# Attention and gated FFN layer: weighing the values in two halves of the queries, a fourth slot for projections, shorter products of zeros

## The chip, the cores and the metric

The kernel runs on one core of a Trainium2 chip. The core has TensorE (matrix products into PSUM, 8 banks of 128 x 512 fp32), VectorE, ScalarE, GpSimd (which does not see PSUM) and SyncE, which here only issues DMAs. The metric is the device time of one execution in microseconds (us), as the median of several runs.

## The reference

One transformer layer with conditioning: B = 2, S = 1024, D = 256, 16 heads of 16, hidden width 1024, all fp32.

```python
xn = _modulate(_layernorm(x, ln1_w, ln1_b), *split(t_emb @ wt_attn + bt_attn))
q, k, v = (xn @ wq + bq), (xn @ wk + bk), (xn @ wv + bv)      # by head
attn = softmax(einsum('bhqd,bhkd->bhqk', q, k) / sqrt(hd))
x = x + (einsum('bhqk,bhkd->bhqd', attn, v) @ wo + bo)
xn = _modulate(_layernorm(x, ln2_w, ln2_b), *split(t_emb @ wt_ffn + bt_ffn))
h = gelu(xn @ w1 + b1)
out = x + (h @ w2 + b2)
```

## The kernel before, in words

Attention is worked in 16 head pairs (PAIRS; two heads of one batch entry), each in 8 steps (TB) of 128 keys: 128 steps. One loop index s counts them; it runs from -13 to 127, and three things of different age go on in one turn s:

- **maxima** of unit s + 13 (LEAD = 13): four products M (score_max, L683) of 128 queries with 512 keys each, for two heads and two sides. VectorE takes the maximum of each of the four banks (tile_max, L946).
- **exponentials** of step s + 2 (AHEAD = 2): four products E (score_exp, L695) of 128 keys with 512 queries; the row that holds the maxima is a 49th row of the operand, so that the product comes out with the maximum subtracted. ScalarE takes the exponential of each bank into one of three buffers probs (exponentials, L798).
- **PV** of step s (weigh_values, L712): four products of V's 17 columns (16 and a column of ones, which gives the sums) with probs, each in its own quarter of the columns of PSUM bank 7. They accumulate over the eight steps of a pair. They are fp32: one instruction in the code is two in the trace, a first and a second pass.

M and E products use 48 and 49 of 64 rows, one head in the upper and one in the lower half of the array, so that an M and the E beside it run together: this is called a pair of products. Before, a turn s is written M E M E PV M E M E, and behind it the turn's other work (side_work): projections Q, K, V of a later block, transposes (T, A, N, turn, out), the output projection O, the first products H of the FFN. "turn" transposes a head pair's maxima so that they can be stored as a row (store_max, on SyncE's queue); "out" transposes a head pair's weighted values, which ScalarE has copied from bank 7 to out_t (L843); VectorE divides by the sums (L968, L971).

The seven other PSUM banks go round: a planner (plan) walks through the program with costs of its own, gives each product the bank that it expects to be free first, and so fixes for which earlier reading each product waits (bank_free): an M waits for the VectorE or ScalarE reading that emptied its bank, an E likewise.

A Q or K projection goes from PSUM through a slot of full (ScalarE, L781), and is split there into two parts of lower precision (parts) by VectorE or GpSimd (split, L464 and L466). A slot may be written again when the projection FULLS = 3 places earlier has been split. GpSimd's first split of the second block waits until the loads of head pairs 1 to 3 have read parts (split_block).

The turns -13 to -1 are the run-up. Where such a turn has no other work, TensorE multiplies zeros into bank 7 (zero_sums, L544), one product of 512 columns.

## Time and profile before

| | us |
|---|---|
| three runs, median (lowest to highest) | 530.13 (527.17 to 531.13) |
| profiled execution | 529.1 |
| its span, first to last instruction | 527.3 |
| TensorE busy | 512.8 |
| VectorE busy | 412.8 |
| ScalarE busy | 333.1 |

The span is the time from the first to the last instruction of the profiled execution; what lies around it belongs to the time as well. Busy times are unions over the span. The run-up ends at about 66 us, the attention steps at about 424 us, the rest is the FFN.

### The profile page before, as it was taken

The page shows a single profiled execution, that of the slowest core. Times are in us where ns is not written, and L with a number is a line of the kernel's source. Part 1 is how long each engine was busy: PE and PEld are TensorE (multiplying, and loading weights), DVE is VectorE, ACT ScalarE, POOL GpSimd, SP SyncE. Part 2 cuts the span into 40 slices and gives each one's busy share as a digit, 9 for nine tenths or more (in the row PEclk, how much of TensorE's full clock was granted, in tenths as well). Part 3 has the DMA queues.
Part 4 walks back from the last instruction along what each step waited for, and adds up shares of the span by engine and source line. Part 5 has one row for each costly group of instructions (what it writes and reads, how often), then busy time and mean ns, then how long its engine had stood idle before and what let it go on. Part 6 is the DMA issues. An engine that isn't in the chain of part 4 may idle for free.

```text
span 527.3 us, 8265 instructions
## 1 busy us (share of the span) xinstructions
PE 512.8 (97%) x3066; PEld 258.3 (49%) x3066; DVE 412.8 (78%) x771; ACT 333.1 (63%) x616; POOL 113.5 (22%) x111
## 2 busy tenths in 40 slices
PE   8999899999999999999999999999999999999997
PEld 4564433333334333333334443334333369898987
DVE  7369789999998899999888999999992039375271
ACT  2341278787887878788777768888788861322140
POOL 3042996000001340000220005660000001650000
PEclk9899899999999999999999999999999999999999
DMA  8268500431403044042204314040000000101011
GB/s 262 68 98 126 188 1 2 62 44 18 61 12 51 1 62 62 1 61 30 33 2 62 44 17 59 3 61 2 1 1 2 0 2 1 40 1 40 1 41 40
DMA packets 12554, 21.90 MB, mean 42 GB/s; under 512 B 2274, under 2 KB 8964, under 8 KB 12036
## 3 DMA queue, kind: packets, MB, share of 16 engines
q1 hardware_dynamic: 11564, 20.14, 22.7%
q10 hardware_dynamic: 952, 1.25, 0.8%
q8 instruction: 24, 0.39, 0.3%
q14 instruction: 14, 0.11, 0.1%
HBM read 6.57 MB, written 2.10 MB: 16 GB/s over the span
## 4 chain that ended last, share of the span: by engine, by line
PE 86%; ACT 4%; SPq 3%; DMA 3%; DVE 2%; issue 1%; ACTq 0%; POOL 0%; POOLq 0%
PE psum L712 23%; PE psum L675 20%; PE psum L683 19%; PE psum L695 12%; SPq L355 3%; PE psum L642 3%; ACT probs L798 3%; PE psum L624 2%; PE psum L611 2%; DVE neg_half L946 1%; PE psum L594 1%; DMA stack<-parts 1%; DMA attn<-in_L_cond_wt_attn 1%; PE psum L544 1%; ACT out_t L843 1%
## 5 line engine op out<-in xcount | busy, mean ns | idle before, releaser
L946 DVE TENSOR_REDUCE neg_half<-psum 128x1 f32<-128x512 f32 x512 | 320.3, 683 | 27.4 <-PE psum L683 22.9
L798 ACT ACTIVATE probs<-psum 128x512 f32<-128x512 f32 x512 | 269.3, 604 | 73.2 <-PE psum L695 72.9
L695 PE MATMUL psum<-stack 49*128 49x512 f32 x512 | 184.2, 451 | 1.6 <-ACT probs L798 0.2
L683 PE MATMUL psum<-stack 48*128 48x512 f32 x512 | 169.1, 438 | 3.3 <-ACT probs L798 3.2
L683 PEld LDWEIGHTS psum<-stack 48*128 48x128 f32 x512 | 78.9, 185 | 135.1 <-ACT probs L798 72.8
L712 PE MATMUL psum<-probs,v_sb 128*17 128x512 f32 x1024 | 134.7, 598 | 0.3 <-ACT probs L798 0.2
L695 PEld LDWEIGHTS psum<-stack 49*128 49x128 f32 x512 | 78.7, 184 | 35.6 <-ACT probs L798 29.3
L806 ACT ACTIVATE hid_full<-psum,cols 128x512 f32<-128x512 f32 x32 | 21.7, 688 | 50.7 <-PE psum L675 50.7
L675 PE MATMUL psum<-w_high,stack 128*128 128x256 f32 x256 | 46.9, 283 | 0.0
L464 POOL CAST parts<-full 128x512 fp32r<-128x512 f32 x12 | 7.3, 610 | 175.3 <-DMA stack<-parts 149.1
L675 PE MATMUL psum<-xn_of,w_high 128*128 128x512 f32 x128 | 41.0, 402 | 0.0
L675 PEld LDWEIGHTS psum<-w_high,stack 128*128 128x128 f32 x256 | 40.2, 192 | 0.2
L675 PE MATMUL psum<-w_low,stack 128*128 128x256 f32 x128 | 36.2, 283 | 0.0
L712 PEld LDWEIGHTS psum<-probs,v_sb 128*17 128x17 f32 x1024 | 17.0, 95 | 37.9 <-ACT probs L798 21.7
L485 POOL TENSOR_SCALAR std<-mean_var 128x8 f32<-128x8 f32 x2 | 0.6, 291 | 135.8 <-DVE mean_var L990 135.8
L982 DVE TENSOR_TENSOR x_sb<-psum,x_sb 128x256 f32<-128x256 f32 x16 | 6.0, 424 | 29.9 <-PE psum L675 29.9
L675 PEld LDWEIGHTS psum<-xn_of,w_high 128*128 128x128 f32 x128 | 23.5, 188 | 5.4 <-issue 0.2
L1018 DVE TENSOR_TENSOR stack<-hid_full,stack 128x512 fp32r<-128x512 f32 x32 | 24.8, 775 | 1.1
L675 PE MATMUL psum<-xn_of,w_low 128*128 128x512 f32 x64 | 25.3, 395 | 0.0
L968 DVE RECIPROCAL rsum<-psum 128x16 f32<-128x16 f32 x16 | 4.0, 249 | 26.8 <-PE psum L624 26.8
L675 PEld LDWEIGHTS psum<-w_low,stack 128*128 128x128 f32 x128 | 24.5, 192 | 0.2
L781 ACT ACTIVATE full<-psum,cols 128x512 f32<-128x512 f32 x16 | 11.0, 687 | 19.0 <-PE psum L594 10.8
(87 smaller groups left out, 401.8 us busy)
## 6 DMA issues: line engine op xcount, KB each, us to landing
stack<-parts SPq DMA_DIRECT2D x90, 128.0 KB, 4.5
w_sb<-in_L_cond_w SPq DMA_DIRECT2D x2, 1024.0 KB, 9.3
out_dram<-x_sb SPq DMA_DIRECT2D x8, 256.0 KB, 2.2
x_sb<-in_x SPq DMA_DIRECT2D x3, 512.0 KB, 7.5
stack<-parts SPq DMA_DIRECT2D x9, 64.0 KB, 2.4
x_sb<-in_x ACTq DMA_DIRECT2D x1, 512.0 KB, 3.5
attn<-in_L_cond_wt_attn ACTq DMA_DIRECT2D x1, 512.0 KB, 7.0
attn<-in_L_cond_wt_ffn SPq DMA_DIRECT2D x1, 512.0 KB, 8.2
```

Source lines behind the costliest of these rows:

```text
L355: engine.dma_start(stack[row:row + HD, slot:slot + 2, tokens].bitcast(F32), parts[p0:p0 + HD, q_part:3 + k_part:2 + k_part - q_part, token ...
L611: last = nc.tensor.matmul(to[:, piece * D:(piece + 1) * D], xn_t[:, k, token:token + P], wv_sb[:, k, :], start=(k == 0), stop=(k == DC - 1))
L642: last = nc.tensor.matmul(to[:, piece * D:(piece + 1) * D], attn_t[:, tg % 2, k, at:at + P], wo_sb[:, k, :], start=(k == 0), stop=(k == DC ...
L675: mm = nc.tensor.matmul(to, w[a], act[b], start=first and i == 0, stop=last and i == 2)
L683: nc.tensor.matmul(psum[:, bank["M", unit, side, h], :], stack_side(p, h, KS, 0)[:, qc * P:(qc + 1) * P], stack_side(p, h, KS, 1)[:, side ...
L695: nc.tensor.matmul(psum[:, bank["E", step, j], :], stack_side(p, h, KS + 1, 1)[:, kc * P:(kc + 1) * P], queries[:, half, :, :], start=True ...
L712: last = nc.tensor.matmul(psum[32 * j:32 * j + VW, PV_BANK, :], v_sb[:, b, kc, c * (H // DC) + head + j % 2, :], probs[:, step % PROBS, j, :],
L781: nc.scalar.activation(full[:, n % FULLS, :], src, ACT.Identity, bias=cols[:, col:col + 1]).then_inc(act_done, 1)
L798: nc.scalar.activation(probs[:, step % PROBS, j, :], psum[:, bank["E", step, j], :], ACT.Exp, scale=SCALE).then_inc(act_done, 1)
L806: nc.scalar.activation(hid_full[:, n % 4, :], psum[:, bank["H", tg, f], :], ACT.Gelu, bias=cols[:, B1 + f:B1 + f + 1]).then_inc(hid_full_r ...
L946: nc.vector.tensor_reduce(neg_half[:, p % 2, side, TB * h + qc:TB * h + qc + 1], psum[:, bank["M", unit, side, h], :], axis=AX_X, op=ALU.m ...
L1018: nc.vector.tensor_tensor(hid_low[:, f, :], hid_full[:, n % 4, :], hid_high[:, f, :], ALU.subtract).then_inc(hid_ready, 1)
```

## The change

Five things. A step that is no first step of a pair, has no projection, output projection or such transposes beside it and lies ahead of step 115 weighs its values in two halves of the queries (in_halves): the first half behind two pairs of products, the second behind all four. Elsewhere PV stays whole, at its old place, or, in the first step of a pair that follows a halved step, at the end of the step. ScalarE's copy of the sums moves behind the first exponential of the next step where the last step is halved (sums_after, take_sums). The turn transposes leave side_work for a place of their own at the end of the step. full gets a fourth slot (the statistics buffer bn shrinks to half for its room), and the last K projection of the second block, the T transposes and the V projections behind it come two turns earlier. The turns -2 and -1 hold two products of zeros of 256 columns each in place of one of 512; two of the turns before have one of 512.

```diff
-    FULLS = 3
+    FULLS = 4
...
-        for p in range(PAIRS):
-            spread(TB * (p + 1) - LEAD, 1, pieces(("turn", p, 0)))
-            if p + 1 < PAIRS:
-                spread(TB * (p + 1), 1, pieces(("out", p, 0)))
+        for p in range(PAIRS - 1):
+            spread(TB * (p + 1), 1, pieces(("out", p, 0)))
+
+        turned_in = {TB * (p + 1) - LEAD: ("turn", p, 0) for p in range(PAIRS)}
         spread(-LEAD, 2, pieces(("Q", 1, 1), ("T", 2, 0), ("T", 2, 1), ("V", 2, 0), ("V", 2, 1)))
-
-        spread(-LEAD + 6, 2, pieces(("K", 1, 1), ("T", 3, 0), ("T", 3, 1), ("V", 3, 0), ("V", 3, 1)))
+        spread(-LEAD + 4, 2, pieces(("K", 1, 1), ("T", 3, 0), ("T", 3, 1), ("V", 3, 0), ("V", 3, 1)))
...
+        def in_halves(s):
+
+
+            return s % TB != 0 and not any(piece[0] in "QKOAN" for piece in side_work[s]) and s + LEAD < STEPS
+
+
+        sums_after = {}
+        for p in range(PAIRS - 1):
+            last_step = TB * p + TB - 1
+            sums_after.update({last_step + 1: (p, 1)} if in_halves(last_step) else {last_step: (p, 2)})
+
...
+            fill = []
+            if s < 0:
+                weighing = []
+                if scores:
+                    fill = [(2, 256), (4, 256)]
+                elif not side_work[s] and s not in turned_in:
+                    fill = [(4, 512)]
+            elif s % TB == 0:
+                weighing = [(2 if s and not in_halves(s - 1) else 4, slice(0, 512))]
+            elif in_halves(s):
+                weighing = [(2, slice(0, 256)), (4, slice(256, 512))]
+            else:
+                weighing = [(2, slice(0, 512))]
...
+                line += [("PV", queries) for at, queries in weighing if at == couple]
+                line += [("Z", n) for at, n in fill if at == couple]
+                if couple == TURN_AT and s in turned_in:
+                    line.append("turn")
...
+            line += [("PV", queries) for at, queries in weighing if at == 4]
+            line += [("Z", n) for at, n in fill if at == 4]
+            if TURN_AT == 4 and s in turned_in:
+                line.append("turn")
+            line.append("W")
...
+                    if token[0] == "PV":
+                        clock["pe"] += 0.1 + token[1].stop / 512.0 * 0.9 - token[1].start / 512.0 * 0.9
+                        if s % TB == TB - 1 and token[1].stop == 512:
+
+                            clock["scalar"] = max(clock["scalar"], clock["pe"] + FILL) + 0.6
+                    elif token[0] == "Z":
+                        clock["pe"] += 0.2 + 0.9 * token[1] / 512.0
+                    elif token == "turn":
+                        visit(turned_in[s] + (0,), 0.4)
...
-                    nc.tensor.matmul(psum[:, PV_BANK, :], out_t[:, 0:P], out_t[:, :], start=True, stop=True)
+                    nc.tensor.matmul(psum[:, PV_BANK, 0:n], out_t[:, 0:P], out_t[:, 0:n], start=True, stop=True)
...
+                    last = nc.tensor.matmul(psum[32 * j:32 * j + VW, PV_BANK, queries],
+                                            v_sb[:, b, kc, c * (H // DC) + head + j % 2, :], probs[:, step % PROBS, j, queries],
+                                            start=(kc == 0), stop=(kc == TB - 1 and queries.stop == 512))
+                if queries.stop == 512:
+                    last.then_inc(pv_step, 1)
...
+            def take_sums(p):
+
+                act.wait_ge(pv_step, TB * (p + 1))
+                if p:
+
+                    act.wait_ge(dve_psum, place["out", p - 1, 0])
+                nc.scalar.copy(out_t[:, :], psum[:, PV_BANK, :]).then_inc(out_t_ready, 1)
...
+                step, done = s + AHEAD, 0
+                if PROBS <= step < STEPS:
+
+                    act.wait_ge(pv_step, step - PROBS + 1)
+                for token in sequence(s):
+                    if token == "turn":
+                        if reader(turned_in[s]) == "scalar":
+                            read_bank(turned_in[s])
+                    elif token[0] == "E":
+                        exponentials(step, SCORE_ORDER[token[1]])
+                        done += 1
+                        if s in sums_after and done == sums_after[s][1]:
+                            take_sums(sums_after[s][0])
+                if s in sums_after and done < sums_after[s][1]:
+                    take_sums(sums_after[s][0])
...
-                    nc.vector.bn_stats(bn[:, t, :], x_sb[:, t, :]).then_inc(stats_step, 1)
+                    nc.vector.bn_stats(bn[:, t % TB, :], x_sb[:, t, :]).then_inc(stats_step, 1)
```

What this makes of TensorE's queue in a plain step (step 21 before; L683 is M, L695 is E, L712 is PV; the names in brackets are what the instruction waits for: smax_read counts VectorE's maxima, act_done ScalarE's readings):

```order
L683 MATMUL psum<-stack 128x512 [waits act_done]
L695 MATMUL psum<-stack 128x512 [waits smax_read]
L683 MATMUL psum<-stack 128x512 [waits smax_read]
L695 MATMUL psum<-stack 128x512 [waits act_done]
L712 MATMUL psum<-probs,v_sb 17x512 [waits act_done]
L712 MATMUL psum<-probs,v_sb 17x512 x3
L683 MATMUL psum<-stack 128x512 [waits smax_read]
L695 MATMUL psum<-stack 128x512 [waits act_done]
L683 MATMUL psum<-stack 128x512 [waits smax_read]
L695 MATMUL psum<-stack 128x512 [waits act_done]
```

and now (a plain step; L717 is M, L729 is E, L746 is PV):

```order
L717 MATMUL psum<-stack 128x512 [waits act_done]
L729 MATMUL psum<-stack 128x512 [waits smax_read]
L717 MATMUL psum<-stack 128x512 [waits act_done]
L729 MATMUL psum<-stack 128x512 [waits smax_read]
L746 MATMUL psum<-probs,v_sb 17x256 [waits act_done]
L746 MATMUL psum<-probs,v_sb 17x256 x3
L717 MATMUL psum<-stack 128x512 [waits act_done]
L729 MATMUL psum<-stack 128x512 [waits smax_read]
L717 MATMUL psum<-stack 128x512 [waits act_done]
L729 MATMUL psum<-stack 128x512 [waits smax_read]
L746 MATMUL psum<-probs,v_sb 17x256 [waits act_done]
L746 MATMUL psum<-probs,v_sb 17x256 x3
```

PV stands in two pieces of 256 columns, one in the middle and one at the end, and each E now waits for a maximum, each M for an exponential, where the second E of a step waited for an exponential.

TensorE's queue in the turns -9 to -5 before (L544 zeros, L594 the K projection, L582 T, L618 the turn transpose, L611 V, L683 M):

```order
L544 MATMUL psum<-out_t 128x512
L683 MATMUL psum<-stack 128x512 x4
L544 MATMUL psum<-out_t 128x512
L683 MATMUL psum<-stack 128x512 x4
L594 MATMUL psum<-xn_t,wk_sb 128x512 x2
L683 MATMUL psum<-stack 128x512 x4
L582 MATMUL psum<-ident,attn 128x128 x8
L683 MATMUL psum<-stack 128x512 x4
L618 MATMUL psum<-ident,neg_max 16x128
L611 MATMUL psum<-wv_sb,xn_t 128x256 x4
```

and now in the turns -9 to -4 (L628 K, L616 T, L645 V, L652 turn, L578 zeros, L717 M):

```order
L628 MATMUL psum<-xn_t,wk_sb 128x512 x2
L717 MATMUL psum<-stack 128x512 x4
L616 MATMUL psum<-ident,attn 128x128 x8
L717 MATMUL psum<-stack 128x512 x4
L645 MATMUL psum<-wv_sb,xn_t 128x256 x4
L717 MATMUL psum<-stack 128x512 x4
L645 MATMUL psum<-wv_sb,xn_t 128x256 x4
L717 MATMUL psum<-stack 128x512 x4
L652 MATMUL psum<-ident,neg_max 16x128
L717 MATMUL psum<-stack 128x512 x4
L578 MATMUL psum<-out_t 128x512
```

The projection, T and V moved up to the place of two products of zeros; zeros stand behind the turn transpose now.

TensorE's queue at the first step of a pair before (L624 is out):

```order
L695 MATMUL psum<-stack 128x512
L712 MATMUL psum<-probs,v_sb 17x512 x4
L683 MATMUL psum<-stack 128x512
L695 MATMUL psum<-stack 128x512
L683 MATMUL psum<-stack 128x512
L695 MATMUL psum<-stack 128x512
L624 MATMUL psum<-ident,out_t 128x128 x4
L683 MATMUL psum<-stack 128x512
```

and now (L658 is out):

```order
L729 MATMUL psum<-stack 128x512
L717 MATMUL psum<-stack 128x512
L729 MATMUL psum<-stack 128x512
L717 MATMUL psum<-stack 128x512
L729 MATMUL psum<-stack 128x512
L746 MATMUL psum<-probs,v_sb 17x512 x4
L658 MATMUL psum<-ident,out_t 128x128 x4
L717 MATMUL psum<-stack 128x512
```

PV moved from the middle of the step to its end, ahead of out.

## Rows read from the trace of the kernel before

**Rows 1.** The page: engines over the span; granted clock by slices.

```profile
PE 512.8 (97%) x3066; PEld 258.3 (49%) x3066; DVE 412.8 (78%) x771; ACT 333.1 (63%) x616; POOL 113.5 (22%) x111
...
PEclk9899899999999999999999999999999999999999
```

**Rows 2.** Windows, eight plain steps: us, then busy PE, PEld, DVE, ACT, POOL.

```profile
119.89:141.30 21.41, 21.02 (x135) 7.87 (x133) 20.67 (x37) 17.11 (x34) 0.00 (x0) 1.00 0.30 37
```

**Rows 3.** Timeline of one plain step: start, duration, engine, line, operation.

```profile
128.93 0.73 PE L695 MATMUL psum<-stack 49*128 49x512 f32 x2
...
129.26 0.64 PE L683 MATMUL psum<-stack 48*128 48x512 f32 x2
...
129.49 2.06 ACT L798 ACTIVATE probs<-psum 128x512 f32<-128x512 f32 x4 [0.56 <-PE psum L695]
...
130.14 0.18 PEld L695 LDWEIGHTS psum<-stack 49*128 49x128 f32 x1 [0.45 <-ACT probs L798]
...
130.57 1.05 PE L712 MATMUL psum<-probs,v_sb 128*17 128x512 f32 x8
...
131.56 0.50 PE L683 MATMUL psum<-stack 48*128 48x512 f32 x1
```

**Rows 4.** Timeline of VectorE in the run-up, 44 to 72 us.

```profile
55.58 0.29 DVE L952 TENSOR_TENSOR neg_max<-neg_half 128x16 fp32r<-128x16 f32 x1
...
56.33 2.49 DVE L946 TENSOR_REDUCE neg_half<-psum 128x1 f32<-128x512 f32 x4 [0.46 <-PE psum L683]
...
58.73 0.27 DVE L963 CAST neg_max_t<-psum 16x128 fp32r<-16x128 f32 x1
...
61.05 9.98 DVE L946 TENSOR_REDUCE neg_half<-psum 128x1 f32<-128x512 f32 x16 [2.05 <-PE psum L683]
...
71.74 0.69 DVE L946 TENSOR_REDUCE neg_half<-psum 128x1 f32<-128x512 f32 x1 [0.71 <-PE psum L683]
```

**Rows 5.** Timeline of TensorE around two pairs ahead of a PV.

```profile
301.81 0.49 PE L683 MATMUL psum<-stack 48*128 48x512 f32 x1
...
302.14 0.40 PE L683 MATMUL psum<-stack 48*128 48x512 f32 x1
...
302.47 1.05 PE L712 MATMUL psum<-probs,v_sb 128*17 128x512 f32 x8
```

**Rows 6.** Timeline of TensorE, two cuts: fp32 products of 256 columns.

```profile
61.50 1.24 PE L611 MATMUL psum<-wv_sb,xn_t 128*128 128x256 f32 x5
...
61.72 1.24 PE L611 MATMUL psum<-wv_sb,xn_t 128*128 128x256 f32 x5
```

**Rows 7.** Timeline of VectorE behind the sums of a head pair.

```profile
301.95 0.25 DVE L968 RECIPROCAL rsum<-psum 128x16 f32<-128x16 f32 x1
...
302.23 0.42 DVE L971 TENSOR_TENSOR attn<-psum,rsum 128x256 f32<-128x256 f32 x1
```

**Rows 8.** Windows around steps 85 to 89, columns as before.

```profile
315.97:326.82 10.85, 10.76 (x70) 4.10 (x68) 10.82 (x23) 8.86 (x18) 4.62 (x5) 1.00 0.32 35
```

**Rows 9.** Waits in the run-up, 44 to 72 us: total, times, longest.

```profile
POOL parts L464 <- DMA stack<-parts: 9.2, 1, 9.2
...
ACT full L781 <- POOL parts L466: 8.0, 1, 8.0
```

**Rows 10.** Timeline of TensorE in the run-up, 44 to 72 us.

```profile
54.77 1.09 PE L582 MATMUL psum<-ident,attn 128*128 128x128 f32 x8 [2.26 <-ACT full L781]
...
57.13 3.46 PE L611 MATMUL psum<-wv_sb,xn_t 128*128 128x256 f32 x8
...
61.18 1.99 PE L611 MATMUL psum<-wv_sb,xn_t 128*128 128x256 f32 x8
```

**Rows 11.** Windows, 57 to 61 us; the 0.60 is the granted clock.

```profile
57.00:61.00 4.00, 4.00 (x13) 2.86 (x13) 2.00 (x5) 0.37 (x1) 3.92 (x6) 0.60 0.91 317
```

**Rows 12.** Timeline of SyncE's queue: the first maximum row.

```profile
59.02 1.44 SPq L408 DMA_DIRECT2D stack<-neg_max_t  x2
```

**Rows 13.** The page, part 6: half head loads, us to landing.

```profile
stack<-parts SPq DMA_DIRECT2D x9, 64.0 KB, 2.4
```

More of the change, by code:

```diff
@@ L698, in score_exp, with weigh_values @@
                                  start=True, stop=True).then_inc(act_psum, 1)
-            def weigh_values(step):
+            def weigh_values(step, queries):
                 p, kc = divmod(step, TB)
@@ L711, in weigh_values @@
                 for j in range(4):
-                    last = nc.tensor.matmul(psum[32 * j:32 * j + VW, PV_BANK, :],
-                                            v_sb[:, b, kc, c * (H // DC) + head + j % 2, :], probs[:, step % PROBS, j, :],
-                                            start=(kc == 0), stop=(kc == TB - 1))
-                last.then_inc(pv_step, 1)
+                    last = nc.tensor.matmul(psum[32 * j:32 * j + VW, PV_BANK, queries],
[3 more added lines that the diff above has]
+                    last.then_inc(pv_step, 1)
             for piece in head_work:
@@ L738, in _ @@
                 for token in sequence(s):
-                    if token == "PV":
-                        weigh_values(s)
+                    if token[0] == "PV":
+                        weigh_values(s, token[1])
+                    elif token[0] == "Z":
+                        zero_sums(1, token[1])
+                    elif token == "turn":
+                        side_piece(*turned_in[s], 0)
                     elif token == "W":
@@ L749, in _ @@
                             score_exp(step, SCORE_ORDER[couple])
-                if s < 0 and not side_work[s]:
-                    zero_sums(1)
             for piece in tail_work:
@@ L876, in variances @@
                 for t in range(4 * tg, 4 * tg + 4):
[L877 removed]
+                    last = nc.vector.bn_aggr(mean_var[:, t, :], bn[:, t % TB, :])
                 last.then_inc(var_ready, 1)
@@ L1004, in _ @@
                         both_halves(unit // TB)
+                if s in turned_in and reader(turned_in[s]) == "vector":
+                    read_bank(turned_in[s])
                 for item in closed_in(side_work[s], "vector"):
```

37 lines of the change are left out of this document (6 added, 31 removed).

## The prediction

> **What bounds the kernel now.** I read the page first: TensorE is busy 512.8 of 527.3 us and its clock stands at the upper level of 2.4 GHz nearly throughout [rows 1]. Taken as it stands this says that only less TensorE work can help. But a matmul's end is modelled, so busy shares must be checked inside a stage. Of 128 attention steps (numbered 0 to 127) most carry no other work; a stretch of eight of them, one head pair, takes 21.41 us, in which VectorE is busy 20.67 and ScalarE 17.11 [rows 2]. Three engines near full, none of them at its floor: so next the step itself, start by start.
>
> In a plain step [rows 3] the pairs (a maxima product L683 and an exponential product L695, side by side on the two halves of the rows) start at 128.93 and 129.26, more follow, and the step's last exponential product starts alone at 130.14: its weight load shows 0.45 us idle, released by ScalarE. That is a loop through one PSUM bank: product at 128.93, exponentials from 129.49 (0.56 later), the bank read about 0.6 after that, product at 130.14, PV at 130.57 (0.43), next pair at 131.56 (0.99), which is where the loop began. Sum 2.63 us, and it sets the step. What would the engines need without it? VectorE: four maxima in 2.49 us of which the last takes 0.69 [rows 4], so one per 0.60 us, 2.40 a step. ScalarE: four exponentials in 2.06 [rows 3]. TensorE: two pairs ahead of PV take 0.66 (301.81 to 302.47) [rows 5], PV 0.99 [rows 3], two more pairs without an interruption about 0.5: 2.15. So a step costs 0.23 us more than its slowest engine, because during PV nobody gets new products, and afterwards all want them at once.
>
> **The change part by part: PV in halves.** 69 steps (1 to 7, 9 to 15, ..., 114) now run pair, pair, half, pair, pair, half. Nothing leaves TensorE; it gains interruptions. From rows: two pairs up to PV 0.66 [rows 5]. Half a PV has not been run; its two passes are fp32 products of 256 columns, and such products start 0.215 us apart (five in 1.24 us, at 61.50 and, one further, 61.72) [rows 6]. A whole PV would be 2 x 0.43 by that and takes 0.99, so 0.13 is fixed; a half is 2 x 0.215 + 0.13 = 0.56. The step: 2 x (0.66 + 0.56) = 2.44 us on TensorE, 0.3 more than it needs now, but 0.19 below the 2.63 that it takes. Bounds: no fixed part at all, 0.495, where VectorE's 2.40 would set the step; no saving at all, 0.99. I stay near the low end, since the products of 256 columns lie nearest in kind.
>
> Does a bank loop still bind? The listing shows maxima products waiting for exponentials and exponential products for maxima. The tightest case is the last maxima product of a step, which waits for that step's first exponential: 0.56 + 0.6 + 0.05 after the first pair, 1.2 us; TensorE gets there at 0.66 + 0.56 + 0.33 = 1.55. Free. So TensorE (2.44) and VectorE (2.40) share the bound.
>
> The pairs' switch is the dear part: a lone product to PV takes 0.43 where two pairs follow each other in 0.33 [rows 3, 5]. The Trainium skill agrees (TensorEngine Tiling, Key Properties: changing the tiling mode, not merely the tile, drains the engine) and gives no time. A second PV per step is not free, and the 0.13 and 0.66 hold that price already.
>
> Per block of eight the floor is VectorE's: 32 x 0.602 = 19.3, plus the cast (0.2 of pitch, 0.27 long), the minimum of the halves (about 0.1) [rows 4], and the reciprocal and product that follow the sums, 0.25 + 0.42 [rows 7]: 20.2. TensorE: 7 x 2.44 + 0.1 for the transpose, plus the undivided step with the sums' transposes behind PV, about 2.6: 19.8. At the sums VectorE holds banks for 0.67 and some of that will show; I take 20.45, a gain of 0.96 a block. 49 of the halved steps stand in seven such blocks: **6.8 us**. The other 20 lie in short stretches between steps 85 and 114; VectorE has nothing to give in the first (busy 10.82 of 10.85 us [rows 8]), so of 20 x 0.14 (a seventh of 0.96 each) = 2.8 I take **2.1**. Between: if VectorE's 20.2 is reached, 1.2 a block; if the sums cost a full 0.67 more, 0.5.
>
> ScalarE's copy of the sums moves behind the next step's first exponential, since the last half ends a step; PV of step 8p waits for it and so stands at its step's end, where the sums' transposes interrupt the pairs anyway. Before, PV and those transposes were two interruptions. ScalarE has 0.5 us of slack a step; cost nothing. The exponentials' wait for a free probability buffer now ends with the second half, at about the start of the next pair, and the first exponential starts 0.56 behind that start: covered, and dear (up to 0.5 a step) only if the half ends that much later. The turn transpose stands behind the second half: one interruption less, in the 0.96.
>
> **The fourth slot and the earlier projections.** In the run-up the exponentials are not there yet and VectorE's maxima set the pace. GpSimd waits 9.2 us for the head loads before it may overwrite the parts; ScalarE waits 8.0 us for GpSimd to free a slot for the last K projection [rows 9]; TensorE then stands 2.26 us for that projection's bank, the clock falls to its lower level of 1.2 GHz (0.60 of full over 57 to 61 us), and the next V products take 3.46 us instead of 1.99 [rows 10, 11]. VectorE drains its backlog meanwhile and then sits idle 0.46 and 2.05 us [rows 4]. With four slots the projection needs only a split that was made long before, so the K, T and V pieces two steps earlier find no wait. TensorE's run-up to step -5 then costs 1.75 to 2.65 us a step (0.66 for two couples of maxima products, and T at 1.09 or V at 1.99 [rows 10]) against VectorE's 2.40, with no long stop. VectorE starts its twelfth unit now at 61.05 + 8 x 0.62 = 66.0; unbroken it would be 55.58 + 0.19 + 12 x 0.602 + 0.2 = 63.2: 2.8 us. What may come late next is the maximum row, stored from 59.02 [rows 12]: the cast is at about 58.2 instead of 58.7, the two issues take 1.4, and the landing is not shown; with 2.4 us for it (an estimate, from the 64 KB head loads [rows 13]) it is there at 62, and the products that need it are due at about 62.7. It is covered, by little.
>
> **The zeros.** Steps -2 and -1 (the run-up is numbered -13 to -1) hold two products of 256 columns in place of one of 512: the same columns, one switch more a step, and the pace of a plain step, 2.44, instead of 2.85 (two units from 66.0 to 71.74, with 0.71 idle at the end [rows 4]): 0.8 gained. Together with the 2.8 I take **3.3** for the run-up; bounds 0 (another wait in its place) and 4.2. The statistics buffer of half size costs nothing: its reuse lies tens of microseconds apart on one engine. Behind step 114 nothing in the order changes.
>
> **Sum.** 529.1 (the profiled execution, span 527.3 and 1.8 around it) - 6.8 - 2.1 - 3.3 = 516.9. It lies 1.0 below the median of the runs, 530.13, so the median after should be 517 to 518. I say **517**.
>
> **The rivals.** *Halving buys nothing.* If a half costs 0.655 instead of 0.55, the step is 2.63 again and only the run-up is won: 525.8. Against it: the 256-column products at 0.215 [rows 6]. For it: no row shows a half PV, with four products and four loads for each 0.215 pass. Chance 0.12. The Trainium skill speaks for this rival (TensorEngine Tiling, Instruction Overhead: some 60 cycles for each matmul); by that page eight more products would be 0.2 us a step (an estimate), all of the gain. The trace disagrees so far: eight products of a PV and its two switches have 0.13 of fixed time between them.
>
> *The other side: a pass is priced by its instructions, not by its columns.* Then a half costs as much as a whole, 0.99, the step is 2 x (0.66 + 0.99) = 3.30, 69 x 0.67 = 46 us more than now: 529.1 + 46 - 3.3 = 572. It outweighs the run-up from 0.68 a half upwards (3.3 / 69 / 2 above 0.655). Against it stands the 0.215 again. Chance 0.04.
>
> *VectorE or the banks keep half of it.* The blocks come to 20.95 (reductions wait at the sums, or a loop binds in the order that was not shown): 529.1 - 3.4 - 1 - 3.3 = 521.4. Chance 0.15.
>
> *The slot does not do it.* The run-up stops elsewhere, or the clock drops in the sparse steps -5 to -3, which hold two products of zeros now where there is little else: the last costs 1.5 (3.46 against 1.99), 518.4; no gain at all there gives 520.2. This lies within the likeliest case's spread.
>
> **How the numbers follow.** The forecast, 517 with a spread of 513 to 520.5, has 0.69. The range takes in the third rival and stops short of the first: 512.5 to 525. Within 1% (about what this measurement can tell from no change) means 524.8 to 535.4: only the first rival, 0.12. Slower 0.04, faster 0.84.
>
> **What will show it.** In the profile after: a half PV with four of its eight products 0.22 to 0.23 behind the other four, and the next pair 0.55 behind the start; plain steps of 2.44 to 2.50; eight of them 20.4; the 0.45 idle of the lone product gone. ScalarE's wait of 8.0 on GpSimd gone, no idle of 2 us on VectorE ahead of 66 us, the first exponential some 2.8 us earlier. The tail, from the last exponential on, within 0.5 of now. I am wrong if halves start 0.6 or more ahead of the next pair, or if VectorE's maxima still pause once a step.

## The result and the profile after

The changed kernel takes 524.75 us (median of 22 executions, 519.95 to 537.36) against 527.92 us before (22 executions, 526.79 to 531.13): ratio 0.9918, 95% interval 0.9898 to 0.9937. The ratio leaves out executions that took over 1.5% more than the fastest of their kernel, here three of after (530 to 537 us, clocks 0.965 to 0.977). That is 3.2 us gained by the medians and 4.3 by the ratio, where 12.2 had been forecast. Executions of the kernel after differ from each other by the mean granted clock of TensorE: the two at 1.000 took 519.95 and 520.55 us, those at 0.997 521.0 to 521.8, at 0.990 524.4 to 526.0, at 0.987 525.1 to 526.9. The profiled one (521.69 us, span 519.9, clock 0.997) is one of the better ones, so its page shows only a part of what happened.

The page of after: engines, then granted clock by slices, to be held against [rows 1].

```profile
PE 507.3 (98%) x3620; PEld 257.3 (49%) x3620; DVE 410.4 (79%) x771; ACT 339.3 (65%) x616; POOL 113.6 (22%) x111
...
PEclk9999999999999999999999999999999999999999
```

The timeline of after around a plain step, in the same columns as [rows 3]; L746 is PV, L717 the maxima products, L729 the exponential products, L835 the exponentials, L991 the maxima.

```profile
125.72 3.67 DVE L991 TENSOR_REDUCE neg_half<-psum 128x1 f32<-128x512 f32 x6
...
126.40 0.62 PE L746 MATMUL psum<-probs,v_sb 128*17 128x256 f32 x8
126.96 0.49 PE L717 MATMUL psum<-stack 48*128 48x512 f32 x1
...
127.62 0.63 PE L746 MATMUL psum<-probs,v_sb 128*17 128x256 f32 x8
...
128.84 0.63 PE L746 MATMUL psum<-probs,v_sb 128*17 128x256 f32 x8
```

From a half's start to the next pair 0.56 us, from half to half 1.22, a step 2.44: the forecast to the hundredth. The lone product with its 0.45 us of idle weight load [rows 3] is gone.

Windows over eight plain steps of after, and over the stretch from the first exponentials to step 11; columns as in [rows 2].

```profile
116.30:137.10 20.80, 20.44 (x191) 7.57 (x189) 20.23 (x37) 17.75 (x33) 0.00 (x0) 1.00 0.31 39
```
```profile
62.00:90.00 28.00, 27.00 (x215) 11.15 (x212) 27.97 (x45) 22.12 (x41) 26.01 (x15) 1.00 0.01 1
```

A block takes 20.80 us, not 20.45, against 21.41 before [rows 2]. VectorE's busy time of 20.23 is the floor that the prediction worked out (20.2); what is added to it is more than was allowed. In the second window VectorE is busy in 27.97 of 28.00 us: it has become what the start of the attention waits for, though not all of that busy time is work, as is seen below.

The run-up of after on VectorE, then the first exponentials on ScalarE.

```profile
55.71 0.64 DVE L997 TENSOR_TENSOR neg_max<-neg_half 128x16 fp32r<-128x16 f32 x1
56.27 2.47 DVE L991 TENSOR_REDUCE neg_half<-psum 128x1 f32<-128x512 f32 x4
58.66 0.27 DVE L1008 CAST neg_max_t<-psum 16x128 fp32r<-16x128 f32 x1
58.86 16.25 DVE L991 TENSOR_REDUCE neg_half<-psum 128x1 f32<-128x512 f32 x27
```
```profile
62.13 1.08 ACT L835 ACTIVATE probs<-psum 128x512 f32<-128x512 f32 x2 [6.19 <-PE psum L729]
```

None of the idle times of [rows 4] is left, and the first exponential stands at 62.13 us where it stood at 65.39. Some 2.8 us had been forecast there, 3.26 came. The stop of 2.26 us at the last K projection [rows 10] and the half clock behind it [rows 11] are gone.

So two of the three terms are there where they were looked for, and the time is not. Two places in the timeline of TensorE in after show where to look. The first is the turn (L652) of head pair 1, in turn s = 3 of the loop; the second the undivided turn s = 16 with the sums' transposes (L658). From here on steps are counted by their exponentials, and a step lasts from its first exponential to that of the next: step k lies in turn s = k - 2, so the turn of pair 1 falls into step 5, and the undivided steps are 10, 18, 26 and so on.

```profile
77.00 0.63 PE L746 MATMUL psum<-probs,v_sb 128*17 128x256 f32 x8
78.21 0.27 PE L652 MATMUL psum<-ident,neg_max 128*16 128x128 f32 x1 [0.59 <-DVE neg_max L997]
78.72 0.50 PE L717 MATMUL psum<-stack 48*128 48x512 f32 x1 [0.24 <-DVE neg_half L991]
```
```profile
109.81 0.49 PE L717 MATMUL psum<-stack 48*128 48x512 f32 x1
...
111.08 0.50 PE L717 MATMUL psum<-stack 48*128 48x512 f32 x1 [0.30 <-ACT probs L835]
...
111.65 1.05 PE L746 MATMUL psum<-probs,v_sb 128*17 128x512 f32 x8
112.63 0.66 PE L658 MATMUL psum<-ident,out_t 128*128 128x128 f32 x4
113.22 0.50 PE L717 MATMUL psum<-stack 48*128 48x512 f32 x1
```

What the turn waits for at the first place is the minimum of the two halves of pair 1's maxima (neg_max; L997 on VectorE, L952 before). It is shown here in after and then in before, each time with what GpSimd (POOL) runs around it, the split of FFN weights:

```profile
75.75 2.32 DVE L997 TENSOR_TENSOR neg_max<-neg_half 128x16 fp32r<-128x16 f32 x1
...
73.47 4.56 POOL L533 TENSOR_TENSOR w_low<-w_sb,w_high 128x2048 fp32r<-128x2048 f32 x1
```
```profile
79.97 0.18 DVE L952 TENSOR_TENSOR neg_max<-neg_half 128x16 fp32r<-128x16 f32 x1
...
73.47 4.57 POOL L499 TENSOR_TENSOR w_low<-w_sb,w_high 128x2048 fp32r<-128x2048 f32 x1
```

The split runs at the same time in both. Before, the minimum came behind it and took 0.18 us; after, it starts 4.2 us earlier, inside the split, takes 2.32 us and ends 0.04 us behind the split. In twelve profiles of this study the minimum starts inside the split, and wherever that is, it ends 0.03 to 0.04 us behind it; in ten of them it takes 2.0 to 2.9 us. So VectorE's busy time holds a wait of some 2.1 us here. No run moves GpSimd's split; that VectorE waits for GpSimd is read from these ends and not tested by a run of its own.

### The profile page after: what moved, and what is told of

Same layout as the page of the kernel before. It is cut to its first block, busy times and chain, and to the rows that moved or that the text cites. A ratio compares the mean times of both kernels' runs of the same rounds, so it can differ in the third digit from the quotient of the medians.

```text
span 519.9 us, 9372 instructions
## 1 busy us (share of the span) xinstructions
PE 507.3 (98%) x3620; PEld 257.3 (49%) x3620; DVE 410.4 (79%) x771; ACT 339.3 (65%) x616; POOL 113.6 (22%) x111
## 4 chain that ended last, share of the span: by engine, by line
PE 89%; DVE 6%; ACT 2%; DMA 1%; SPq 1%; issue 1%; ACTq 0%
PE psum L746 25%; PE psum L717 21%; PE psum L709 20%; PE psum L729 10%; DVE neg_half L991 5%; PE psum L676 3%; PE psum L628 3%; PE psum L645 2%; PE psum L658 2%; ACT probs L835 1%; DMA full<-in_L_cond_bv 1%; PE psum L665 1%; PE psum L684 1%; PE psum L616 1%; DVE neg_max L997 1%
## 5 line engine op out<-in xcount | busy, mean ns | idle before, releaser
L991 DVE TENSOR_REDUCE neg_half<-psum 128x1 f32<-128x512 f32 x512 | 314.8, 678 | 17.2 <-PE psum L717 16.4
L835 ACT ACTIVATE probs<-psum 128x512 f32<-128x512 f32 x512 | 276.8, 599 | 68.6 <-PE psum L729 63.2
L729 PE MATMUL psum<-stack 49*128 49x512 f32 x512 | 184.9, 452 | 0.1
L717 PE MATMUL psum<-stack 48*128 48x512 f32 x512 | 182.0, 447 | 3.0 <-ACT probs L835 2.0
L746 PE MATMUL psum<-probs,v_sb 128*17 128x256 f32 (+1 forms) x1576 | 148.6, 449 | 1.0 <-ACT probs L835 0.2
L717 PEld LDWEIGHTS psum<-stack 48*128 48x128 f32 x512 | 75.5, 185 | 114.0 <-ACT probs L835 62.6
L729 PEld LDWEIGHTS psum<-stack 49*128 49x128 f32 x512 | 75.7, 185 | 14.8 <-ACT probs L835 11.8
L746 PEld LDWEIGHTS psum<-probs,v_sb 128*17 128x17 f32 x1576 | 26.5, 95 | 69.2 <-ACT probs L835 46.2
L1063 DVE CAST stack<-hid_full 128x512 fp32r<-128x512 f32 x32 | 15.7, 490 | 9.3 <-ACT hid_full L843 9.3
```

Source lines behind the costliest of these rows:

```text
L717: nc.tensor.matmul(psum[:, bank["M", unit, side, h], :], stack_side(p, h, KS, 0)[:, qc * P:(qc + 1) * P], stack_side(p, h, KS, 1)[:, side ...
L729: nc.tensor.matmul(psum[:, bank["E", step, j], :], stack_side(p, h, KS + 1, 1)[:, kc * P:(kc + 1) * P], queries[:, half, :, :], start=True ...
L746: last = nc.tensor.matmul(psum[32 * j:32 * j + VW, PV_BANK, queries], v_sb[:, b, kc, c * (H // DC) + head + j % 2, :], probs[:, step % PRO ...
L835: nc.scalar.activation(probs[:, step % PROBS, j, :], psum[:, bank["E", step, j], :], ACT.Exp, scale=SCALE).then_inc(act_done, 1)
L991: nc.vector.tensor_reduce(neg_half[:, p % 2, side, TB * h + qc:TB * h + qc + 1], psum[:, bank["M", unit, side, h], :], axis=AX_X, op=ALU.m ...
L1063: nc.vector.tensor_copy(hid_high[:, f, :], hid_full[:, n % 4, :]).then_inc(hid_high_ready, 1)
```

## The experiments

Names: the change has a run-up part (fourth slot, earlier projections, short zeros) and the halves. Theory A says that the clock falls because of the halves, and so in the attention; B that it falls because of the run-up part, at first: within the run-up. From the filled turn on B is narrowed to the stop at the turn of pair 1, with C (the zeros themselves) as its rival. Where the expectations speak of VectorE's backlog at that turn, it is for the most part the long minimum shown above. Where nothing else is said, only the quoted line differs from the changed kernel.

**The change again.** No edit.

> The changed kernel itself, for a second profile and more times. Its executions lie between 518 us at a mean granted clock of 1.000 and 526 us at 0.981; a plain halved step takes 2.44 us where the clock is up. Theory A (the clock falls in the attention steps, because of the halves): a profile with a clock below 0.997 shows stretches at 1.2 GHz between 66 and 390 us, and the time is 518 + 0.4 per thousandth of clock. Theory B (the clock falls only in the run-up, where zeros were taken away): such stretches lie ahead of 66 us.

524.87 us, ratio 0.9941 [0.9921, 0.9961], clocks 0.987 to 0.993. This time the profiled execution has the fall. Its timeline around the turn of pair 1, and windows around what follows (the last but two column is the granted clock):

```profile
76.63 0.27 PE L652 MATMUL psum<-ident,neg_max 128*16 128x128 f32 x1 [0.78 <-DVE neg_max L997]
77.14 0.50 PE L717 MATMUL psum<-stack 48*128 48x512 f32 x1 [0.24 <-DVE neg_half L991]
```
```profile
68.00:74.50 6.50, 6.50 (x68) 2.15 (x60) 6.27 (x11) 5.04 (x11) 6.42 (x3) 1.00 0.00 1
74.50:79.19 4.69, 3.58 (x33) 1.46 (x29) 4.69 (x7) 2.77 (x6) 4.55 (x3) 1.00 0.01 3
79.19:89.43 10.24, 10.24 (x62) 3.05 (x59) 7.42 (x12) 5.54 (x10) 7.49 (x5) 0.50 0.00 1
89.43:96.00 6.57, 6.21 (x52) 2.44 (x56) 5.56 (x11) 4.87 (x10) 0.00 (x0) 1.00 0.48 50
```

TensorE is without a gap from 68 to 75.9 us, stands 0.78 and 0.24 us there, and 2 us behind that the clock is at 1.2 GHz for 10.24 us. Steps 5 to 8 take 3.80, 3.95, 4.27 and 4.01 us, 16.0 in all, where the profiled execution that kept its clock took 3.62, 2.97, 2.44 and 2.44, 11.5: 4.6 us for one fall. Nothing at half clock comes later in the attention. A fall at this place is what A expected, and B as it was first put did not.

**The run-up part alone**, PV whole everywhere.

```diff
-            return s % TB != 0 and not any(...) and s + LEAD < STEPS
+            return False
```

> PV whole in every step; the fourth slot, the earlier projections and the short zeros stay. Theory A: the clock stays at 0.994 to 1.000 in every execution, and the time is the run-up's gain alone, 527.9 - 4 = 524, with a spread of 2. Theory B: the clock varies as in the changed kernel, down to 0.98, and the time goes to 526 to 530.

528.17 us, ratio 1.0000 [0.998, 1.0021], clocks 0.987 to 1.000. The clock falls without any half (531.7 us at 0.987, 530.1 at 0.989), where A expected 0.994 or more throughout: A falls as it was put. Where it fell is not seen, since the profiled execution kept its clock (its stop at the turn is 0.68 us). The halves make the fall more frequent: 3 of 12 executions have 0.990 or less here, 18 of 28 in the changed kernel.

**The halves alone**, with slots, projections and zeros as before.

```diff
-    FULLS = 4
+    FULLS = 3
-        spread(-LEAD + 4, 2, pieces(("K", 1, 1), ...))
+        spread(-LEAD + 6, 2, pieces(("K", 1, 1), ...))
-                if scores:
-                    fill = [(2, 256), (4, 256)]
-                elif not side_work[s] and s not in turned_in:
+                if not side_work[s] and s not in turned_in:
```

> Three slots, projections and zeros at their old places; PV in halves as in the change. Theory A: the clock varies from execution to execution, 0.96 to 0.994, time 522 to 534. Theory B: clock 0.990 to 0.994 throughout as before the change, time 521 to 523.

522.34 us, ratio 0.9894 [0.9877, 0.9911], clocks 0.993 to 0.997: with less of the change, faster than the change. TensorE has no idle ahead of its turn of pair 1.

**The last step of a pair whole too.**

```diff
-            return s % TB != 0 and ...
+            return s % TB not in (0, TB - 1) and ...
```

> As the change, but the last step of each head pair stays whole, so the first step has its PV in the middle again and the sums are copied where they were before. If what is missing in the gain (0.6 us a block of eight instead of 0.96) is lost where a whole PV and the sums' transposes now stand behind each other (3.42 us from one step's first exponential to the next), the blocks come to 20.6 with six halves of 2.44, as fast as now or faster by 0.2 a block: 517 to 519 at full clock. If it is lost elsewhere, the blocks cost 0.19 more than now: 520 at full clock. If that stretch is also what lets the clock fall, the clock is 0.997 throughout; if the halves themselves do it (theory A), it varies as now, a little less.

528.93 us, ratio 0.9991 [0.9965, 1.0018]. The profiled execution has a block of 21.45 us, as before the change and not the 20.6 or 21.0 that were expected, and the half clock from 79.15 to 89.39 us behind a stop of 1.11 us at the turn of pair 1; one that kept its clock (0.999) took 524.2 us. So one undivided step more in eight costs some 4 us of the halves' gain (524.2 against 519.95), and the fall is there as well.

**A product of zeros ahead of the turn of pair 1.** B, narrowed: the clock falls because TensorE stops there. The product fills the stop.

```diff
                 elif kind == "turn":
                     _, p, _ = item
+                    if p == 1:
+                        nc.tensor.matmul(to, out_t[:, 0:P], out_t[:, :], start=True, stop=True)
                     pe.wait_ge(neg_ready, p + 1)
```

> The change, with one product of zeros of 512 columns (result overwritten, as all zeros are) put into the turn's own bank ahead of the wait for the maxima of head pair 1; nothing else. Theory B (the clock falls about 1 us behind the turn of pair 1, where TensorE stands idle for 0.6 to 0.8 us until VectorE, which has a backlog, has made the last maxima): the idle time ahead of that turn is under 0.2 us, no stretch at 1.2 GHz between 79 and 90 us, mean granted clock 0.993 or more in every execution, median 518.5 to 521.5 us, ratio to the kernel before 0.981 to 0.987. Theory C (the clock falls because of the shorter zeros in the run-up, and the stop at the turn has nothing to do with it): 523.5 to 526.5 us as the change in the first call, clocks of 0.987 to 0.993, and a half-clock stretch of some 10 us near 79 to 90 us.

520.21 us, ratio 0.9847 [0.982, 0.9874], clocks 0.997 to 1.000. The timeline around the turn, L652 now the zeros and L654 the turn, and the window behind it:

```profile
77.23 0.62 PE L748 MATMUL psum<-probs,v_sb 128*17 128x256 f32 x8
77.78 1.12 PE L652 MATMUL psum<-out_t 128*128 128x512 f32 x2
78.75 0.27 PE L654 MATMUL psum<-ident,neg_max 128*16 128x128 f32 x1
```
```profile
79.50:90.00 10.50, 10.47 (x100) 4.38 (x100) 10.50 (x19) 8.87 (x17) 8.95 (x6) 1.00 0.00 1
```

One more product makes the kernel faster by 3.7 to 5 us (ratio 0.9847 against 0.9918 and 0.9941, times 528), since the clock stays at 2.4 GHz. By itself it saves nothing: steps 5 and 6 take 3.61 and 2.96 us, against 3.62 and 2.97 in the profile of after that kept its clock. It is the best version of this study, ahead of both kernels.

**The turn of pair 1 one step later.**

```diff
-        turned_in = {TB * (p + 1) - LEAD: ("turn", p, 0) for p in range(PAIRS)}
+        turned_in = {TB * (p + 1) - LEAD + int(p == 1): ("turn", p, 0) for p in range(PAIRS)}
```

> The change, with the turn of head pair 1 alone one step later (step 4 in place of step 3); zeros, projections and halves as in the change. Theory B: VectorE has the maxima done by then, TensorE has no idle of 0.5 us there, and the result is as with the filled turn, 518.5 to 522 us, clocks 0.993 or more; if instead the wait for a free bank (0.24 us and more at the next maxima) takes the turn's place with the same length, the clock still falls and it stays at 524 to 526. Theory C: 523.5 to 526.5 us with clocks of 0.987 to 0.993 whatever TensorE waits for.

524.51 us, ratio 0.9914 [0.9882, 0.9947], clocks 0.986 to 0.997. The stop only moved: it is now a wait for a bank, since VectorE is held in the minimum of pair 1 (2.88 us in this run) until 78.38 us. Both theories allowed for this outcome, so it does not tell them apart. Timeline of TensorE and the window at half clock:

```profile
79.04 0.50 PE L729 MATMUL psum<-stack 49*128 49x512 f32 x1 [1.23 <-DVE neg_half L991]
```
```profile
79.87:90.11 10.24, 10.24 (x60) 2.95 (x59) 7.54 (x13) 5.30 (x10) 8.61 (x6) 0.50 0.00 1
```

**The zeros of before, the rest of the change.**

```diff
-                if scores:
-                    fill = [(2, 256), (4, 256)]
-                elif not side_work[s] and s not in turned_in:
+                if not side_work[s] and s not in turned_in:
```

> The change with the zeros of the kernel before (one product of 512 columns in every run-up step without side work and without a turn, also in the two steps that have exponentials); the fourth slot, the earlier projections and the halves stay. Theory B: VectorE's backlog is still there, a few tenths smaller because each of the two last run-up steps has the same columns of zeros in one piece; TensorE still stands at the turn of pair 1 and it gives 523 to 526.5 us with clocks of 0.986 to 0.994. Theory C: no half-clock stretch behind 75 us, 519 to 522 us, clocks 0.993 or more.

524.75 us, ratio 0.9930 [0.9895, 0.9964], clocks 0.981 to 0.997; a stop and a half clock as in the change:

```profile
78.43 0.27 PE L650 MATMUL psum<-ident,neg_max 128*16 128x128 f32 x1 [0.97 <-DVE neg_max L995]
```
```profile
80.31:87.14 6.83, 6.83 (x46) 2.08 (x38) 5.52 (x10) 3.64 (x7) 6.75 (x4) 0.50 0.01 1
```

**The short zeros, slots and projections of before.** FULLS = 3 and the second batch at -LEAD + 6.

> The other half of the run-up's edit: three slots and the second batch of projections where the kernel before has it, with the change's two products of 256 zeros in the two last run-up steps, and the halves. Theory B: VectorE idles in the run-up as before, no backlog and no idle of 0.5 us at the turn of pair 1, so no half clock behind 75 us; the run-up is not shortened: 521.5 to 524 us, clocks 0.993 or more, the same as with the halves alone. Theory C: a half-clock stretch near 80 us, 525 to 528.5 us, clocks under 0.99.

521.39 us, ratio 0.9872 [0.985, 0.9894], clocks 0.993 to 0.997; TensorE does not stop at the turn of pair 1, and the minimum starts so late that it meets only the end of GpSimd's split (73.83 to 78.40 us here):

```profile
77.88 0.55 DVE L997 TENSOR_TENSOR neg_max<-neg_half 128x16 fp32r<-128x16 f32 x1
```

With the run before it, C falls: what decides is the fourth slot with the earlier projections (the two were not run apart), which bring the minimum into the split, and not the zeros.

**The converse**: that last kernel, with the turn of pair 1 one step earlier, so that TensorE must stop.

```diff
+        turned_in = {TB * (p + 1) - LEAD - int(p == 1): ("turn", p, 0) for p in range(PAIRS)}
```

> The converse test of theory B, on the version with the old projections and the new zeros, whose turn of pair 1 found its maxima ready and whose clock stayed up (521.4 us, clocks 0.993 to 0.997): here the turn of pair 1 alone stands one step earlier, so that TensorE must wait for VectorE there. Theory B: TensorE idles 0.5 to 1.0 us ahead of that turn, a stretch at 1.2 GHz of some 7 to 10 us begins within 3 us behind it in the profile or in most executions, mean clocks of 0.983 to 0.992 appear, median 523.5 to 527 us. Theory C (the zeros and projections of the run-up decide the clock): the stop costs at most its own length, 521.3 to 522.5 us, clocks 0.993 or more.

524.60 us, ratio 0.9943 [0.9913, 0.9972], clocks 0.983 to 0.997. The median is as B says: executions at 0.996 and 0.997 took 521.7 to 523.2 us, those at 0.990 and less, five of twelve and not most, 526.4 to 529.7. The stop is of another origin here, the maxima are not done yet and the minimum takes 0.19 us. The profiled execution (clock 0.996) had the stop and kept its clock, so its own stretch at half clock was not seen:

```profile
76.94 0.27 PE L652 MATMUL psum<-ident,neg_max 128*16 128x128 f32 x1 [0.90 <-DVE neg_max L997]
```
```profile
78.00:90.00 12.00, 12.00 (x122) 4.37 (x114) 12.00 (x21) 10.62 (x20) 8.96 (x6) 1.00 0.01 2
```

**The run-up part with the clock held**: PV whole as in the run-up run above, and the product of zeros ahead of the turn.

> The run-up's part alone with the clock held up: the change with PV whole everywhere and the product of zeros ahead of the turn of pair 1. Theory B with the gain partly given back (at this turn TensorE waits for VectorE's backlog, so an earlier start of the exponentials is worth only what VectorE had been idle before): clocks 0.994 or more, 525.8 to 527.2 us, 1.2 to 2.2 us under the kernel before. Rival (the whole gain at the first exponential, about 3 us, is there once the clock stays up): 524 to 525.4 us. Theory C: 527.5 to 528.5 us, as without the filled turn.

527.83 us, ratio 0.9992 [0.9975, 1.0009]. This median misses all three expectations but C's, and is not C: its profile has no stretch at half clock behind the turn. Ten of its executions fall in two groups, 525.8 to 526.1 us at 0.999 and 1.000 (four) and 527.6 to 528.6 at 0.997 (six); two more, at 0.981, took 534 and 535 us, and where their clock fell is not seen. The profile of one at 0.997 has its half clock at 11.44 to 14.85 us, in the head, which the change does not touch. In the kernel before, 5 of 22 executions of this comparison have clocks of 0.992 to 0.994, as its profile has (0.994), in which such a stretch in the head comes on top of the one in the run-up. So medians cannot be compared here to a microsecond, and the traces have to do it. Two rows each: VectorE's first maxima and the last exponentials, of before, of this run, of the filled turn with halves, and of the short zeros with old projections.

```profile
35.92 19.62 DVE L946 TENSOR_REDUCE neg_half<-psum 128x1 f32<-128x512 f32 x32 [2.97 <-PE psum L683]
...
420.55 4.18 ACT L798 ACTIVATE probs<-psum 128x512 f32<-128x512 f32 x8
```
```profile
36.34 19.82 DVE L993 TENSOR_REDUCE neg_half<-psum 128x1 f32<-128x512 f32 x32 [2.98 <-PE psum L719]
...
419.51 4.17 ACT L837 ACTIVATE probs<-psum 128x512 f32<-128x512 f32 x8
```
```profile
36.41 19.84 DVE L993 TENSOR_REDUCE neg_half<-psum 128x1 f32<-128x512 f32 x32 [2.98 <-PE psum L719]
...
413.74 3.70 ACT L837 ACTIVATE probs<-psum 128x512 f32<-128x512 f32 x7
```
```profile
36.09 19.63 DVE L991 TENSOR_REDUCE neg_half<-psum 128x1 f32<-128x512 f32 x32 [2.97 <-PE psum L717]
...
413.77 4.17 ACT L835 ACTIVATE probs<-psum 128x512 f32<-128x512 f32 x8
```

From the first maxima to the end of the exponentials: 388.8 us before, 387.3 with the new run-up, 381.0 with new run-up and halves, 381.9 with halves and the old run-up (its zeros short). All four had the clock up in the attention; before and the last one have their run-up's half clock in it. The halves are worth 6.3 or 7.0 us, the run-up 1.5 with PV whole and 0.8 with halves. Where the rest of the run-up's gain goes can be read from the minimum of pair 1. Counted from the first maxima, it starts 3.7 us earlier than before in this run (40.35 for 44.05) but ends only 1.7 earlier; with halves it starts 2.2 us earlier in the filled turn than with the old projections (39.56 for 41.79) and ends 0.5 earlier.

**The sums' transposes one step later**, on top of the filled turn. Where does a block lose its 0.35 us?

```diff
-            spread(TB * (p + 1), 1, pieces(("out", p, 0)))
+            spread(TB * (p + 1) + 1, 1, pieces(("out", p, 0)))
```

> The change with the product of zeros ahead of the turn of pair 1 (as in the filled-turn run), and the transposes of each pair's sums one step later: behind the second half of step 8p+1, in place of right behind the undivided PV of step 8p. Theory D (the block of eight takes 20.8 us and not 20.45 because PV, 0.98 us, and the sums' transposes, 0.6 us, stand one behind the other with no pair between them, and VectorE, which has at most two banks to work on, runs dry for 0.54 us): VectorE's idle at the reciprocal falls to 0.0 to 0.2 us, a block takes 20.3 to 20.5 us, 516 to 518.5 us in all. Rival E (it is ScalarE's copy of the sums, which delays the exponentials and with them the second pair of the step by 0.3 us and more): the idle time stays at 0.4 to 0.6 us, wherever the transposes are, and it gives 519.5 to 521.5 us.

523.54 us, ratio 0.9930 [0.9904, 0.9956]; executions at clock 1.000 took 522.3 to 523.1, against 519.3 to 520.2 for the filled turn. VectorE's idle time at the sums fell from 0.51 to 0.34 in the one step and about 0.1 in the next, yet the two steps 18 and 19 take 2.83 + 3.03 = 5.86 us here and 3.42 + 2.44 = 5.86 there, and the step of the turn became dearer, 2.91 for 2.66. Over the block VectorE is idle 0.50 us here (21.05 less 20.55 busy) and 0.58 there (20.79 less 20.21), though the block is 0.26 longer. D falls: VectorE's idle time is not what makes this difference. The time that E expected is missed as well.

**The transposes ahead of the undivided PV**, on top of the filled turn.

```diff
+            out_first = [piece[0] for piece in side_work[s]] == ["out"] and s % TB == 0
+            if out_first:
+                line.append("W")
             line += [("PV", queries) for at, queries in weighing if at == 4]
...
-            line.append("W")
+            if not out_first:
+                line.append("W")
```

> The change with the product of zeros ahead of the turn of pair 1, and in the undivided step 8p the transposes of the previous pair's sums ahead of PV, in place of behind it (wherever no projection or other block stands in that step). Theory F (TensorE sets the block: the undivided step costs it 3.41 us from its first pair to the next step's first pair, 0.33 + 0.24 + 0.70 up to the lone pair, 0.57 to PV, 0.98 of PV, 0.59 of transposes, and 7 x 2.44 + 0.22 for the turn make 20.7): VectorE's idle at the reciprocal falls to 0.1 to 0.3 us, the step stays at 3.3 to 3.5 us, the block at 20.6 to 20.9, the time at 519 to 521.5 us with clocks of 0.993 or more. Theory G (VectorE's idle of 0.54 us sets the block, since VectorE is busy for all the rest): the block falls to 20.2 to 20.45 us and the time to 515.5 to 518 us.

523.32 us, ratio 0.9901 [0.9869, 0.9933]; at clock 1.000 522.1 to 523.4. The number was missed by both theories. TensorE's way through this step got longer by a wait of its own, and the step followed, 3.83 for 3.42. Timeline around step 18:

```profile
109.21 0.50 PE L723 MATMUL psum<-stack 48*128 48x512 f32 x1 [0.29 <-ACT probs L841]
...
110.19 0.66 PE L664 MATMUL psum<-ident,out_t 128*128 128x128 f32 x4 [0.47 <-ACT probs L841]
110.78 0.13 PEld L752 LDWEIGHTS psum<-probs,v_sb 128*17 128x17 f32 x8 [0.17 <-ACT probs L841]
110.78 1.05 PE L752 MATMUL psum<-probs,v_sb 128*17 128x512 f32 x8
110.88 0.26 DVE L1019 RECIPROCAL rsum<-psum 128x16 f32<-128x16 f32 x1
...
112.30 3.14 DVE L997 TENSOR_REDUCE neg_half<-psum 128x1 f32<-128x512 f32 x5 [0.70 <-PE psum L723]
```

The reciprocal comes without idle time now, but VectorE is idle 0.70 us at the maxima that follow. The transposes wait 0.47 us for an exponential (109.52 to 110.14) that stands behind ScalarE's copy of the sums, and the block is 21.2 us. So G falls: the idle time at the reciprocal went and the block became longer. F's own step and block times are missed too; what speaks for it is that a wait of TensorE made the step longer here, and that TensorE's way through the block of the change adds up to 20.7 of 20.8 us. No run makes that way shorter, so F is argued and not shown.

## Why the prediction was wrong

Forecast and measured, against before: the halves 8.9 us (6.8 + 2.1), measured 6.3 to 7.0; the run-up 3.3, measured 0.8 to 1.5; together 12.2, measured 7.8 in the traces that kept their clock. From these 7.8 the fall of the clock takes about 4.5 in most executions: 3.2 is left. So of the 9.0 us that are missing about half is the clock, and the rest lies in the two terms.

- **The half PV was priced right.** 0.56 to the next pair, steps of 2.44. Both rivals on the price of a pass fall. The Trainium skill's 60 cycles for each matmul (TensorEngine Tiling, Instruction Overhead), which by the prediction's estimate would have added 0.2 us a step and eaten the whole gain, are not in this trace: two halves take 2 x 0.56 us where a whole PV takes 0.99, 0.13 more.
- **The failed step: the clock was kept out of the sum.** It was seen only as a remainder in the rival that the slot doesn't do it, for the sparse run-up steps, at 1.5 us and inside the likeliest case's spread, and none of the signs that it named looks at the clock behind 66 us. It falls elsewhere, behind a stop of TensorE at the turn of pair 1, and costs 4.6 us. That wait was never asked for, though the order shows it: the turn waits for VectorE's last result on its pair. For the kernel with halves this is shown: 18 of 28 executions with the stop have clocks of 0.990 or less, none of 17 with the stop filled (the three runs with halves); and a stop put into a kernel that had none brought five of twelve there, where none of nine without it were (the two runs with the old projections). Other zeros change nothing of that. Not shown are the place of the fall without the halves (3 of 12 with the stop, 2 of 12 with it filled), why the halves make it more frequent, and why the same stop has a fall behind it in some executions only.
- **The run-up was right at its place and wrong as a term.** 3.3 us at the first exponential; but the sum carried them to the end whole, and most of them go at the turn (steps 5 and 6 take 3.61 and 2.96 us even at the upper clock, 2.66 and 2.48 with the old projections). The prediction asked what the earlier start does to banks, slots and the maximum row, and not what GpSimd runs at the new time: the minimum of pair 1 falls into the split of FFN weights and takes 2.0 to 2.9 us in place of 0.18, which leaves 1.7 of 3.7 us with PV whole and 0.5 of 2.2 with halves. That is near the 1.5 and 0.8 measured at the end of the exponentials; the difference is not settled.
- **The block: 0.61 for 0.96** (seven of them 4.3 for 6.7; the prediction's 6.8 is a slip). VectorE's floor was right. TensorE's undivided step was put at about 2.6 and takes 3.41: 1.27 to its lone pair (109.81 to 111.08, 0.30 of it idle until the first exponential has freed a bank), 0.57 to PV, 0.98 of PV, 0.59 of transposes. The loop through a bank that was found harmless in halved steps binds in the undivided one, where no half stands between the first pairs and the last. 7 x 2.44 + 0.22 for the turn + 3.41 = 20.7. That this sum sets the block is argued, see the last run. What ScalarE's copy costs is open: no run moves it alone.
- **The other halved steps**: from step 85 to the end of the exponentials 1.0 us (after against before) to 1.3 (filled turn, halves against PV whole) for 2.1. Not foreseen: the undivided steps 34 and 66, with a projection behind PV, became longer (4.12 for 3.69 us, with new run-up in both), 0.8 us in all.

## What to carry to other kernels

When a change moves an engine's work to an earlier time, look at what the other engines run at that time: here most of the time that was won went into one instruction of VectorE that met a long one of GpSimd, and the profile counts its wait as busy time. Then look for the next instruction of TensorE that needs the late result: a stop of about a microsecond there can cost several through the clock. A product whose result is overwritten, put into a bank that the waiting instruction owns anyway, kept the clock up here in the kernel with halves and cost no time. And a gain at the start of a stage is a term of the sum only if the engine that bounds the stage has less left to do.

## What was unexpected of the hardware

In four traces (the change again, the last step whole, the late turn, the old zeros) TensorE stood 0.8 to 1.2 us at one place of an else nearly unbroken attention; the granted clock went to 0.50 (1.2 GHz) 0.8 to 2.6 us later and stayed there 6.8 or 10.2 us, though TensorE was busy in all of it. Such a stop does not always bring it: 0.90 us in the converse run, 0.68 us with PV whole and 0.59 us in the first profile of after had no fall behind them, so one profile of a kernel is no proof that it keeps its clock. The Trainium skill tells of a related failure (TensorE: Matmul & The Clock Gate, A second HAM failure mode: psum-queue depth-cycling): short idle times between groups of matmuls, in each iteration, make the clock go down and up. Here there was a single place of this kind ahead of the fall.

VectorE's minimum of 128 x 16 numbers took 0.17 to 0.18 us where GpSimd ran nothing beside it, and up to 2.9 us where it started inside GpSimd's split of 4.6 us; it ended 0.03 to 0.04 us behind the split in all twelve of those profiles.
